# Gated cross-attention and FFN layer: kv stage reordered, products of x with 512 columns, last attention slots split from PSUM

## The chip, the cores and the metric

One Trainium2 chip. The kernel runs on all 8 cores, one batch element on each, with no traffic between them. The metric is the device time of the slowest core in microseconds.

## The reference

For each batch element (x and ctx are 256 x 1024, fp32):

```python
n1 = layernorm(x)                                  # no scale, no shift
q = n1 @ Wq.T                                      # 16 heads of 96
k, v = concat([ctx, n1]) @ Wk.T, ... @ Wv.T        # 512 keys, 4 kv heads of 96
x = x + tanh(g_xattn) * (softmax(q k^T / sqrt(96)) v) @ Wo.T
n2 = layernorm(x)
r = sum(top2(n2 @ gate_w))                         # one number per token
f = relu(n2 @ up_w)**2 @ down_w + ((n2 @ fc1_w) @ expert_w * r) @ fc2_w
x = x + tanh(g_ffn) * (layernorm(f) * gamma + beta)
```

## The kernel before

Every fp32 product is made of three matmuls in the fp32r type: an operand a is split in a_hi, its rounded copy, and a_lo = a - a_hi, and a product is hi x hi + hi x lo + lo x hi, accumulated in a PSUM bank (`split_product`, lines 966 to 968). So besides TensorE's matmuls all splits have to be made. ScalarE writes the hi parts (a copy with rounding, helper line 503), and the lo parts are a subtraction on GpSimd (helper line 657, from SBUF alone, since it doesn't reach PSUM) or VectorE (helper line 703).

The order of the work is written out by hand in `steps_main` (one list, STEPS, that all engines follow, each taking from it what is its part; VectorE's order is changed a little in `vector_steps`). RIDERS are steps that ride between the chunks of another step. `bank_plan` gives each job one of the 8 PSUM banks by lanes, in turn; a bank's job begins when the one before it has been read. The stages:

- **kv stage.** `kvA(kc)`, 8 chunks of the context: keys (3 tiles of 128 channels x 256 tokens, the weights stationary) and values (2 tiles of 128 tokens x 384 channels, the context stationary). Chunk weights (kvw) come in 384 KB units through 4 staging buffers w_st, so that unit 4 is loaded when unit 0 has been split. The context is loaded and split two chunks at a time (c_hi, c_lo). x is loaded in two row tiles, normalised on VectorE to xn and transposed on TensorE (`ln1T`, tile 0 after chunk 5, tile 1 after chunk 6) to x_hi and x_lo. Then `kB` (3 key tiles) and `vB` (2 value tiles) for the 256 tokens of x.
- **Attention.** Units of weights are 512 KB (128 x 1024): q0 to q11, then o0 to o11. They go through the 4 staging buffers in order and land in a ring of 4 hi/lo slots; `split_plan` says in which step a unit is split (one ring ahead of its use), EXTRA names units that get slots of their own outside the ring (o7, o8 and the last down unit). Slots 0 to 7 are (kv head, pair of query heads): `score(i, kt)` for 4 tiles of keys, `pv(i-1, kt)` of the slot before, and `max`/`maxT` of the next head group (the exact row maximum goes into the product as extra rows). For each score tile ScalarE writes exp into t32 and into p_hi, and GpSimd p_lo = t32 - p_hi. `sums(i)` and `weigh(i, j)` on VectorE (lines 845, 846 and 857 to 860) take the inverse of the softmax sum (a guess by ScalarE, refined) and scale the output into o32 in SBUF; `osplit(g)` splits a group of three tiles into o_hi and o_lo (128 x 768 on VectorE).
- **Output product.** `o(c)`, 12 chunks into 4 banks (oR); o0, o1 stand after slot 6, o2, o3 after slot 7, o4 to o6 behind pv(7). The last five chunks are held and done bank by bank (`oL`) so that residual, layer norm 2 (`variance`, `refine`, `normalise`, VectorE, lines 724 to 745) and transposes (`ln2T`) can follow.
- **FFN.** fc1, gate, latent, `exp(j)` (4 expert tiles) and `up(j)` (16 tiles). For a tile of up ScalarE writes relu into t32 (line 642), VectorE multiplies it with the bank (line 925) into t32, ScalarE copies to h_hi and VectorE makes h_lo. `down` has 20 chunks of 12 matmuls, the last four bank by bank, then layer norm 3 and the output. In step `down(2)` VectorE makes gamma and beta times the gate and adds beta to the rows (lines 935 to 938).

LO_DVE names the units whose lo part VectorE makes; all others are GpSimd's:

```python
LO_DVE = [U_KV, U_KV + 1] + [U_O + c for c in (3,5,8,10)] + [UNITS - 1]
```

SyncE issues all loads in unit order, each waiting for the lo split of the unit four before it.

## Time and profile before

| what | us |
|---|---|
| median of 3 runs (lowest, highest) | 316.22 (315.93, 316.86) |
| span of the profiled execution, core 1, the slowest | 312.6 |
| spans of the 8 cores | 307.7 to 312.6 |
| TensorE matmuls busy | 291.5 (93%), 1699 of them |
| GpSimd busy | 208.6 (67%) |
| VectorE busy | 182.6 (58%) |
| ScalarE busy | 163.9 (52%) |

The profile has no time of its own execution besides the span; the runs are timed from outside, and their median is 3.6 us above the span. Busy time of pipelined matmuls is modelled, so it says that TensorE had work and not that it was at its peak. The timeline gives for an instruction its start, its length, and in brackets how long its engine was idle before it and what released it. A row with "x3" merges three instructions. Matmuls overlap, so the time that one costs is the distance of starts, not its length.

### The profile page before, as it was taken

Reading aid. Unit: us, or ns where it says so; the run is one execution under the profiler, and the core shown is the slowest. Engines: PE = TensorE matmul, PEld = TensorE weight load, DVE = VectorE, ACT = ScalarE, POOL = GpSimd, SP = SyncE. Lnnn points to the kernel's source line nnn. Section 1 sums busy time; section 2 is a strip of 40 time slices with the busy share of each in tenths; the row PEclk is TensorE's granted clock in tenths of the full one; section 3 lists DMA queues with packets and bytes.
Section 4 is the critical chain, followed back from the end, with each engine's and each line's share of the span. In section 5 each row is a group of like instructions: output and inputs, shape, how many; then the busy total and the mean of one; then the engine's idle time right before and its main releaser. Section 6 shows DMA issues by size and latency. Waiting matters only on the chain.

```text
span 312.6 us, 4493 instructions; the slowest of 8 cores (307.7 to 312.6 us)
## 1 busy us (share of the span) xinstructions
PE 291.5 (93%) x1699; PEld 256.9 (82%) x1699; DVE 182.6 (58%) x270; ACT 163.9 (52%) x269; POOL 208.6 (67%) x108
## 2 busy tenths in 40 slices
PE   6988999999999879999957999999999999999991
PEld 6987999988988758788845778999999988888780
DVE  4598333854839966986994681487522289100366
ACT  3554926477687646879541314455565564334300
POOL 0573626689878856868768236186988899999700
PEclk9999999999999979999995999999999999999998
DMA  7994131422112212003558226234566555467203
GB/s 179 326 303 138 69 135 68 162 109 69 67 67 70 91 46 67 1 1 136 183 154 265 69 86 239 81 126 144 190 209 202 162 190 189 153 213 231 82 2 134
DMA packets 13494, 42.28 MB, mean 135 GB/s; under 512 B 1824, under 2 KB 3104, under 8 KB 13472
## 3 DMA queue, kind: packets, MB, share of 16 engines
q1 hardware_dynamic: 13184, 41.98, 40.8%
q8 instruction: 14, 0.23, 0.3%
q14 instruction: 8, 0.07, 0.1%
q10 hardware_dynamic: 288, 0.00, 0.0%
HBM read 40.93 MB, written 1.05 MB: 134 GB/s over the span
## 4 chain that ended last, share of the span: by engine, by line
PE 58%; DVE 19%; POOL 9%; DMA 6%; issue 2%; ACT 2%; SPq 1%; DVEq 0%; ACTq 0%
PE bank L966 13%; PE bank L967 13%; PE bank L968 13%; POOL w_lo L657 9%; DMA w_st<-in_w_down 3%; DMA c_st<-in_ctxT 3%; PE bank L1000 2%; PE bank L1153 2%; DVE neg_inv L846 2%; PE bank L1154 2%; PE bank L1155 2%; DVE o_lo L703 2%; PE bank L1168 2%; PE bank L1169 2%; PE bank L1167 2%
## 5 line engine op out<-in xcount | busy, mean ns | idle before, releaser
L657 POOL TENSOR_TENSOR w_lo<-w_st,w_hi 128x1024 fp32r<-128x1024 f32 x56 | 138.6, 2497 | 51.4 <-ACT w_hi L503 51.4
L503 ACT ACTIVATE w_hi<-w_st 128x1024 fp32r<-128x1024 f32 x59 | 61.9, 1055 | 27.4 <-DMA w_st<-in_w_down 15.2
L966 PE MATMUL bank<-x_hi,w_hi 128*128 128x256 f32 x224 | 63.9, 285 | 0.0
L967 PE MATMUL bank<-x_lo,w_hi 128*128 128x256 f32 x224 | 63.4, 283 | 0.0
L968 PE MATMUL bank<-x_hi,w_lo 128*128 128x256 f32 x224 | 63.4, 283 | 0.0
L657 POOL TENSOR_TENSOR p_lo<-t,p_hi 128x512 fp32r<-128x512 f32 x32 | 43.2, 1363 | 11.6 <-ACT p_hi L605 11.4
L967 PEld LDWEIGHTS bank<-x_lo,w_hi 128*128 128x128 f32 x224 | 42.9, 192 | 0.6
L966 PEld LDWEIGHTS bank<-x_hi,w_hi 128*128 128x128 f32 x224 | 43.0, 192 | 0.3
L968 PEld LDWEIGHTS bank<-x_hi,w_lo 128*128 128x128 f32 x224 | 42.9, 191 | 0.0
L829 DVE TENSOR_REDUCE row_max<-bank 128x1 f32<-128x512 f32 x32 | 21.6, 690 | 9.4 <-PE bank L1000 8.9
L602 ACT ACTIVATE t<-bank 128x512 f32<-128x512 f32 x32 | 19.1, 598 | 14.8 <-PE bank L1155 14.4
L966 PE MATMUL bank<-w_hi,h_hi 128*128 128x512 f32 x60 | 23.6, 393 | 0.3 <-POOL w_lo L657 0.3
L967 PE MATMUL bank<-w_lo,h_hi 128*128 128x512 f32 x60 | 23.4, 390 | 0.0
L968 PE MATMUL bank<-w_hi,h_lo 128*128 128x512 f32 x60 | 23.4, 390 | 0.0
L925 DVE SCALAR_TENSOR_TENSOR t<-bank,t 128x256 f32<-128x256 f32 x16 | 6.8, 425 | 27.8 <-ACT t L642 27.8
L703 DVE TENSOR_TENSOR extra_lo<-w_st,extra_hi 128x1024 fp32r<-128x1024 f32 x2 | 5.8, 2922 | 27.3 <-ACT extra_hi L503 27.3
L966 PE MATMUL bank<-w_hi,o_hi 128*128 128x512 f32 x40 | 16.6, 414 | 5.3 <-DVE o_lo L703 5.3
L657 POOL TENSOR_TENSOR kvw_lo<-w_st,kvw_hi 128x768 fp32r<-128x768 f32 x6 | 11.5, 1934 | 12.2 <-ACT kvw_hi L503 12.2
L605 ACT ACTIVATE p_hi<-bank 128x512 fp32r<-128x512 f32 x32 | 19.0, 593 | 0.0
L703 DVE TENSOR_TENSOR q_lo<-bank,q_hi 96x256 fp32r<-96x256 f32 (+1 forms) x24 | 10.2, 424 | 13.4 <-ACT q_hi L503 13.1
L503 ACT ACTIVATE q_hi<-bank 96x256 fp32r<-96x256 f32 (+1 forms) x24 | 9.1, 379 | 14.3 <-PE bank L968 14.2
L968 PE MATMUL bank<-w_hi,o_lo 128*128 128x512 f32 x40 | 16.3, 408 | 0.0
(166 smaller groups left out, 661.5 us busy)
## 6 DMA issues: line engine op xcount, KB each, us to landing
w_st<-in_w_down SPq DMA_DIRECT2D x20, 512.0 KB, 4.4
w_st<-in_w_up SPq DMA_DIRECT2D x16, 512.0 KB, 4.8
w_st<-in_w_q SPq DMA_DIRECT2D x12, 512.0 KB, 3.5
w_st<-in_w_o SPq DMA_DIRECT2D x12, 512.0 KB, 3.4
w_st<-in_w_kv SPq DMA_DIRECT2D x7, 384.0 KB, 6.9
w_st<-in_w_fc SPq DMA_DIRECT2D x4, 512.0 KB, 4.3
c_st<-in_ctxT SPq DMA_DIRECT2D x4, 256.0 KB, 7.3
rows<-in_x SPq DMA_DIRECT2D x2, 512.0 KB, 7.5
```

What stands on the lines that cost most here:

```text
L503: copy = lambda o, i_: nc.scalar.activation(o, i_, ACT.Copy)
L602: nc.scalar.activation(t32[:, k % TRING, :], bank[b][:, :], ACT.Exp, scale=SCALE)
L605: nc.scalar.activation(p_hi[:, k % PRING, :], bank[b][:, :], ACT.Exp, scale=SCALE).then_inc(read[b], 1)
L657: return nc.gpsimd.tensor_tensor(out_, x32, hi.bitcast(F32), ALU.subtract)
L703: return v_.tensor_tensor(out_, x32, hi.bitcast(F32), ALU.subtract)
L829: v_.reduce_max(row_max[:, tt * GROUP + h:tt * GROUP + h + 1], bank[b][:, :], AX.X).then_inc(read[b], 1)
L846: link(v_.scalar_tensor_tensor(inv, inv, 2.0, guess, ALU.subtract, ALU.mult))
L925: v_.scalar_tensor_tensor(tile, bank[b][:, 0:SEQ], 0.0, tile, ALU.max, ALU.mult).then_inc(read[b], 1)
L966: mm(out_, w, m, start=first, stop=False)
L967: mm(out_, w, ml, start=False, stop=False)
L968: return mm(out_, wl, m, start=False, stop=final)
L1000: mm(bank[b][:, :], q_hi[g % 2][0:HD, h, tt * P:(tt + 1) * P], k_hi[0:HD, g, :, :].rearrange("p c s -> p (c s)"), start=True, stop=True).t ...
```

## The change

**kv stage.** The context comes in five parts (1, 1, 2, 2, 2 chunks), units 4 to 7 have staging space of their own (kv_st), x(1) is loaded last. Chunk 0's key products of all three parts stand ahead of the value products, with transposes of the identity as fillers (FILL: 5, 4 and 5). Units 1 to 5 are split on ScalarE in two pieces, the key columns first, and on GpSimd units 2 to 7 in two pieces. Both ln1T of tile 0 stand after chunk 6, those of tile 1 ride in vB(0), which now comes ahead of kB; vB(1) stands last. The last context part is wholly split on VectorE.

**Products of x.** x_hi and x_lo lie in one tensor x_parts; keys of x (kB) and up use one matmul with 512 columns (w_hi with x_hi and x_lo side by side, into two halves of the bank) and one with 256 (w_lo with x_hi, into the first half). VectorE adds the halves: for kB in four small ops, for up with a reduce_sum into t32, ScalarE's relu goes back into the bank, VectorE's square too, and h_hi, h_lo are split from the bank.

**Attention.** sums work in the PSUM bank. Score tiles of slots 6 and 7 stay in their banks: exp in place, p_hi copied, p_lo on VectorE. o_lo of groups 0 to 2 moves to GpSimd. The last group is weighed in its banks and split from there. o3, o5, o8, o10 are GpSimd's; o4 and o5 get slots in x's region, o6 and o9 are EXTRA, and the o splits come earlier (O_SPLITS). fc splits are one step earlier.

**Layer norms.** ScalarE makes xn (Identity with scale and bias) for norms 1 and 2, and its Ln takes eps as bias, so one step on VectorE falls away. The gamma and beta work moves from down(2) to up(4), (6), (8), (10).

```diff
+FILL = {"value_hi": 5, "value_lo": 4, "chunk_1": 5}
-LO_DVE = [U_KV, U_KV + 1] + [U_O + c for c in (3,5,8,10)] + [UNITS - 1]
+LO_DVE = [U_KV, U_KV + 1, UNITS - 1]
...
-        s += [("ln1T", kc - (KC - 3), half) for half in range(2)] if KC - 3 <= kc < KC - 1 else []
-    s += [("kB", t) for t in range(HT)] + [("vB", tt) for tt in range(TT)]
+        s += [("ln1T", 0, half) for half in range(2)] if kc == KC - 2 else []
+    s += [("vB", 0)] + [("kB", t) for t in range(HT)] + [("vB", 1)]
...
-    lanes = {"kA": (0, 1, 2), "vA": (3, 4), "ln1T": (5, 6, 7, 5), "kB": (6, 7, 0), "vB": (1, 2),
+    lanes = {"kA": (0, 1, 2), "vA": (3, 4), "ln1T": (5, 6), "kB": (5, 6, 0), "vB": (7, 1),
...
+        if kind == "score" and j[1] >= SLOTS - 2:
+            kind, lane = "late score", (3, 4, 0, 1, 0, 1, 5, 0)
...
+C_PARTS = [(0, 1), (1, 2), (2, 4), (4, 6), (6, 8)]
+KEYS_FIRST = range(U_KV + 1, U_KV + 6)
+EARLY = [U_O + 4, U_O + 5]
+EXTRA = [U_O + 6, U_O + 9, UNITS - 1]
+FC1_SPLITS = {(0, 0): [U_FC1, U_FC1 + 1, U_FC1 + 2], (0, 1): [U_FC1 + 3]}
+O_SPLITS = {("score", 5, 1): [3], ("score", 5, 3): [4], ("score", 6, 1): [5], ("score", 6, 3): [6],
+            ("o", 1): [7], ("o", 2): [8], ("o", 3): [9, 10], ("o", 4): [11]}
...
+                    if k >= POOL_TILES:
+                        nc.scalar.activation(bank[b][:, :], bank[b][:, :], ACT.Exp, scale=SCALE).then_inc(p_exp, 1)
+                        prob_used(act, k - PRING)
+                        act.wait_ge(p_exp, k - POOL_TILES + 1)
+                        copy(p_hi[:, k % PRING, :], bank[b][:, :]).then_inc(p_hi_done, 1)
+                        continue
...
-                        b = when_full(act, s)
-                        if n >= TRING:
-                            act.wait_ge(t_ready, n - TRING + 1)
-                        nc.scalar.activation(t32[:, n % TRING, 0:SEQ], bank[b][:, 0:SEQ],
+                        b, _ = BANK[s]
+                        act.wait_ge(sum_done, s[1] + 1)
+                        nc.scalar.activation(bank[b][:, 0:SEQ], t32[:, n % TRING, 0:SEQ],
                                              ACT.Relu).then_inc(relu_done, 1)
...
-                    link(v_.tensor_tensor(inv, bank[b][HD:P, :], guess, ALU.mult))
-                    link(v_.scalar_tensor_tensor(inv, inv, 2.0, guess, ALU.subtract, ALU.mult))
+                    link(v_.tensor_tensor(bank[b][HD:P, :], bank[b][HD:P, :], guess, ALU.mult))
+                    link(v_.scalar_tensor_tensor(inv, bank[b][HD:P, :], 2.0, guess, ALU.subtract, ALU.mult))
...
+                        v_.reduce_sum(tile, bank[b][:, :].rearrange("p (a s) -> p s a", a=2),
+                                      AX.X).then_inc(sum_done, 1)
                     if waiting:
                         split_tile(waiting)
                     waiting = s
+                    if kind == "up":
+                        dve.wait_ge(relu_done, s[1] + 1)
+                        v_.scalar_tensor_tensor(bank[b][:, SEQ:2 * SEQ], tile, 0.0, bank[b][:, 0:SEQ], ALU.max,
+                                                ALU.mult).then_inc(square_done, 1)
+                        if s[1] == 4:
+                            dve.wait_ge(gb_loaded, 32)
+                            v_.tensor_scalar(gam[:, :], gam[:, :], tg[:, 1:2], None, ALU.mult)
+                        elif s[1] == 6:
+                            link(v_.tensor_scalar(bet[:, :], bet[:, :], tg[:, 1:2], None, ALU.mult))
+                        elif s[1] in (8, 10):
+                            tt = (s[1] - 8) // 2
+                            link(v_.tensor_tensor(rows[:, tt, :], rows[:, tt, :], bet[:, :], ALU.add))
...
+            def column_product(bank_, w, wl, parts, first, final):
+
+                mm(bank_.rearrange("p (a s) -> p a s", a=2), w, parts, start=first, stop=False)
+                return mm(bank_[:, 0:SEQ], wl, parts[:, 0, :], start=False, stop=final)
...
+                    if first:
+
+                        for part, (wp, cp) in enumerate(parts):
+                            if part == 0:
+                                pe.wait_ge(keys_hi, 1)
+                                pe.wait_ge(c_hi_done, 1)
+                            else:
+                                pe.wait_ge(c_ready if part == 1 else keys_lo, 1)
+                            for t in range(HT):
+                                mm(bank[BANK["kA", t][0]][:, 0:SEQ], wp[:, t * P:(t + 1) * P], cp[:, 0, :],
+                                   start=part == 0, stop=False)
+                        keep_busy(NBANK - 1, FILL["value_hi"])
+                        pe.wait_ge(w_hi_done, 1)
+                    for part, (wp, cp) in enumerate(parts):
                         start, stop = first and part == 0, final and part == 2
+                        if first and part == 2:
+                            keep_busy(NBANK - 1, FILL["value_lo"])
+                        elif kc == 1 and part == 0:
+                            keep_busy(NBANK - 1, FILL["chunk_1"])
```

## Rows read from the trace of the kernel before

**Rows 1.** Spans of the cores: us from first to last instruction, mean granted clock.

```profile
core 1: 312.6 us, clock 0.977
```

**Rows 2.** Timeline of TensorE, core 1: start us, us, instruction, [idle before <-releaser].

```profile
8.28 1.01 PE L1072 MATMUL bank<-kvw_hi,c_hi 128*128 128x384 f32 x2 [2.95 <-ACT kvw_hi L503]
...
29.06 0.63 PE L989 MATMUL bank<-ident,xn 128*128 128x128 f32 x4 [2.05 <-DVE x_lo L703]
...
108.08 0.50 PE L1153 MATMUL bank<-q_hi,k_hi 100*128 100x512 f32 x1 [0.80 <-DVE q_hi L834]
...
114.84 0.47 PE L1000 MATMUL bank<-k_hi,q_hi 96*128 96x512 f32 x1 [1.83 <-DVE row_max L829]
...
166.45 0.79 PE L966 MATMUL bank<-w_hi,o_hi 128*128 128x512 f32 x1 [5.26 <-DVE o_lo L703]
...
180.80 0.66 PE L989 MATMUL bank<-ident,xn 128*128 128x128 f32 x4 [0.96 <-DVE xn L745]
```

**Rows 3.** TensorE again, spacing of matmuls; last, the page's granted clock in 40 slices.

```profile
1.52 3.27 PE L980 MATMUL bank<-ident 128*128 128x128 f32 x15 [1.52 <-POOL ident L669]
...
31.65 0.28 PE L966 MATMUL bank<-x_hi,kvw_hi 128*128 128x256 f32 x1
...
40.27 0.34 PE L966 MATMUL bank<-kvw_hi,x_hi 128*128 128x384 f32 x1
...
48.59 0.28 PE L966 MATMUL bank<-x_hi,w_hi 128*128 128x256 f32 x1
...
143.34 0.40 PE L966 MATMUL bank<-w_hi,o_hi 128*128 128x512 f32 x1
...
148.79 0.39 PE L1167 MATMUL bank<-p_hi,v_hi 128*128 128x512 f32 x1
...
171.73 0.39 PE L966 MATMUL bank<-extra_hi,o_hi 128*128 128x512 f32 x1
...
PEclk9999999999999979999995999999999999999998
```

**Rows 4.** Timeline of the kv stage: ScalarE, then VectorE (last row).

```profile
9.15 0.84 ACT L503 ACTIVATE kvw_hi<-w_st 128x768 fp32r<-128x768 f32 x1 [0.92 <-DMA w_st<-in_w_kv]
...
18.41 0.85 ACT L503 ACTIVATE kvw_hi<-w_st 128x768 fp32r<-128x768 f32 x1 [3.09 <-DMA w_st<-in_w_kv]
...
29.73 0.60 ACT L503 ACTIVATE x_hi<-bank 128x512 fp32r<-128x512 f32 x1 [2.08 <-PE bank L989]
...
40.18 2.37 ACT L503 ACTIVATE k_hi<-bank 96x256 fp32r<-96x256 f32 x6
...
42.27 1.75 DVE L703 TENSOR_TENSOR k_lo<-bank,k_hi 96x256 fp32r<-96x256 f32 x4 [0.35 <-issue]
```

**Rows 5.** Timeline of VectorE, slots 2 to 4.

```profile
104.16 2.61 DVE L846 SCALAR_TENSOR_TENSOR neg_inv<-neg_inv,inv_guess 32x512 f32<-32x512 f32 x1
...
111.95 2.03 DVE L703 TENSOR_TENSOR o_lo<-o,o_hi 128x768 fp32r<-128x768 f32 x1
...
119.23 0.68 DVE L846 SCALAR_TENSOR_TENSOR neg_inv<-neg_inv,inv_guess 32x512 f32<-32x512 f32 x1
```

**Rows 6.** Timeline of GpSimd, slot 6.

```profile
129.45 5.50 POOL L657 TENSOR_TENSOR p_lo<-t,p_hi 128x512 fp32r<-128x512 f32 x4 [1.10 <-ACT p_hi L605]
```

**Rows 7.** Timeline of VectorE, second layer norm, tile 0.

```profile
177.61 3.13 DVE L745 TENSOR_SCALAR xn<-rows,mv,rstd 128x512 f32<-128x512 f32 x2
```

**Rows 8.** Timeline of ScalarE, GpSimd and VectorE, FFN; last, row_max in the costliest groups.

```profile
224.83 0.38 ACT L642 ACTIVATE t<-bank 128x256 f32<-128x256 f32 x1 [1.24 <-PE bank L968]
...
226.24 2.40 POOL L657 TENSOR_TENSOR w_lo<-w_st,w_hi 128x1024 fp32r<-128x1024 f32 x1 [0.23 <-ACT w_hi L503]
...
209.03 2.29 DVE L703 TENSOR_TENSOR moe_lo<-t,moe_hi 128x256 fp32r<-128x256 f32 x1
...
254.81 2.89 DVE L935 TENSOR_SCALAR gam<-gam,tg 128x1024 f32<-128x1024 f32 x1
...
L829 DVE TENSOR_REDUCE row_max<-bank 128x1 f32<-128x512 f32 x32 | 21.6, 690 | 9.4 <-PE bank L1000 8.9
```

More of the change, by code:

```diff
@@ L248, in split_plan @@
         u = unit_of(s)
-        if u is not None:
+        if s in O_SPLITS:
+            plan[s] += [U_O + c for c in O_SPLITS[s]]
+        elif u is not None and s[0] != "o":
             plan[s] += ahead(u)
-        if s == ("o", OT - HELD["o"] - RING):
-            plan[s] += EXTRA[:2]
-        elif s == ("down", DC - HELD["down"] - 1):
+        if s == ("down", DC - HELD["down"] - 1):
             plan[s] += EXTRA[2:]
@@ L742, in normalise @@
[L742 to L746 removed]
+                if n == len(C_PARTS) - 1:
+                    dve.wait_ge(c_loaded[n], 16)
+                    part = slice(*C_PARTS[n])
+                    v_.tensor_copy(c_hi[:, part, :], c_st[:, part, :]).then_inc(last_c_hi, 1)
+                    dve.wait_ge(last_c_hi, 1)
+                else:
+                    dve.wait_ge(c_hi_done, n + 1)
```

377 lines of the change are left out of this document (242 added, 135 removed).

## Prediction, on record before the changed kernel ran

> **What bounds the kernel now.** I read the cores first. Core 1 is the slowest, 312.6 us, and is the one profiled [rows 1]. The median of the runs, 316.22 us, is 3.6 us more than this span; I take these 3.6 us as unchanged, make the sum against the span, and subtract it from the median. The busy table has TensorE at 291.5 us of the span, so I listed its gaps next: the six that matter most are 0.80 to 5.26 us [rows 2]. Elsewhere it streams, so beside the gaps only its own instructions, the half clock, the start and the tail can give time. The other engines matter where they end a gap or will open one.
>
> **What a matmul costs.** 72 matmuls of 256 columns with their weight loads lie between 31.65 and 40.27, 0.120 us each; 24 of 512 columns between 143.34 and 148.79, 0.227 us each [rows 3]. After the 5.26 us gap 12 matmuls take 166.45 to 171.73, 0.440 us each: the row of granted clocks has 5 in the slice from 164 to 172 (the 22nd of 7.8 us), the 1.2 GHz level, so 5.28 us stand for 2.72.
>
> **1. The kv stage.** First matmuls wait for chunk 0's value columns until 8.28, run slowly to about 11, and two more gaps follow, the longer one 2.05; the next product starts at 31.65 [rows 2, 3]. The change finishes chunk 0's key parts first and fills waits with 5+4+5 transposes. Fifteen such take 3.27 us at the start [rows 3], 0.22 each, so the last nine cost 2.0 us. I still take 8.28 for the value columns (ctx now comes in smaller pieces but they are third in the queue as before): three parts of two 384-column matmuls at about 0.175, 1.05, and four fills, 0.87, end chunk 0 at 10.2; five fills bring chunk 1 to 11.3. Its weights land at 9.15 and are split by 10.0 [rows 4], so the filler and not the load sets this. From there a chunk is 6 x 3 matmuls, 2.12 us by 0.120 and 0.175: chunks 1 to 6 end at 24.0, the first two transposed halves at 24.9, chunk 7 at 27.0. The loads must keep up: w_kv(5) lands at 18.4 and is needed at 19.8 [rows 4]; staging space of their own lets 4 to 7 be issued without waiting for splits, which pays for x(0) being ahead. The value tile vB(0) needs only x tile 0, and the transposes of tile 1 (0.9 us) ride in it. The five second-half tiles took 31.65 to 48.59, 16.9 us; 24 times three 256-column matmuls become one of 512 and one of 256, 0.360 less 0.347, 0.3 in all. They end at 27.0+0.9+16.9-0.3 = 44.5 instead of 48.6: 4.0 saved. What is late next: q(0,0) now takes the bank of kB(0). ScalarE's list from the last x_hi (29.73) to the first k_hi of kB (40.18) [rows 4] moves with that x_hi to 31.55; without its waits it gets there at 41.8, then v_hi 0.5, k_hi 0.8 and four k_lo, 1.75 [rows 4], free the bank at 44.8 against 44.5. Cost 0.3 (0 to 1.0). **Sum 3.7**, bounds 0 (see the first rival) and 5.5 (fills that cost nothing).
>
> **2. Slots 3 to 5.** The gaps of 0.80 and 1.83 follow a VectorE chain: neg_inv with both inputs in SBUF takes 2.61 where the same op takes 0.68 when GpSimd rests, and o_lo adds 2.03 [rows 5]. The sum now stays in PSUM (0.69 by the other PSUM ops) and o_lo goes to GpSimd. That takes 3.9 off the chain, more than both gaps: 2.6. In return GpSimd's queue gets o_lo and the splits of o3 and o4 ahead of p_lo(5,1) and p_lo(5,3). From 119.6: three w_lo of 2.4 and four p_lo of 1.36 end at 132.2, and pv(5,3) wants its tile at 131.6. Cost 0.5 (0 to 2). **Sum 2.1.**
>
> **3. Slots 6, 7 and the last group.** The products of o(7) and o(8) run until 161.03, and the gap behind them ends with VectorE's o_lo [rows 2]; in its chain stand a neg_inv that is stretched again as in [rows 5], a split of o(10) and the o_lo of 768 columns. After the change neither the split nor SBUF inputs are in it. pv(7) starts at 148.79 with 12 matmuls [rows 3] and ends at 151.5; guess until 153.0; sums 0.7+0.7; six weigh ops of 0.42 (a k_lo op of the same size, a quarter of 1.75 [rows 4], has 0.44) to 157.0; two o_hi copies in 1.0, the second o_lo at 158.8. That is 2.2 us before 161.03, so the gap goes and the clock with it: 5.26+0.16 until the next matmul, and 2.56 of half clock: 8.0. The o4 to o11 splits are earlier on GpSimd; its eight p_lo (5.50 for four [rows 6]) pay for four w_lo from VectorE (9.6), and its three o_lo (5.8) fall where it idles. VectorE gets the eight p_lo at 0.69. Queued behind them: weigh 5 and later steps; waiting for them: o(0), whose banks 3 and 4 now hold scores (6,0), (6,1). By 133.3 and 134.0 against 133.0 and 134.0: cost 0.3 (0 to 1.5). **Sum 7.7**, bounds 2.5 (if only half the chain shortens) and 8.0.
>
> **4. Second layer norm.** The 0.96 gap waits for two contended xn ops, 3.13 us [rows 7]; ScalarE does them at 0.6 each. It comes after four fc splits in its queue, which end near 163, the statistics near 169. **Gain 1.0** (0 to 1.0); every later use has 0.4 us or more.
>
> **5. Up stage.** Per chunk the row spacings give 0.013 us; 128 chunks: 1.6. [...] Against it: relu now waits for VectorE's sum. A unit's path from full is 0.1 + reduce 0.69 + 0.1 + relu 0.38 + w_hi 1.05 + 0.1 + w_lo 2.40 = 4.8 [rows 8], and the unit that needs it starts 5.55 later: 0.7 us slack, before it was 1.85. At the start of the stage it does not hold: moe_lo (both inputs in SBUF) waits for GpSimd, 2.29 instead of 0.4 [rows 8]; from exp(0) on GpSimd holds the ports for 206.5 to 208.9, to 211.8 and to 214.6, one moe_lo slips into each pause, and the reduce of up(2), full at 212.7, starts behind them at about 215.0; relu, w_hi and w_lo follow, so that w_lo of up(5) ends at 219.7 and is wanted at 218.3: 1.4. The four gamma/beta/rows ops, 2.88 each under contention [rows 8], now stand in front of reduce(5), (7), (9), (11); most find GpSimd's pause. **Sum 1.6 less 1.5 = 0.1**; bounds -3 and +1.6. Writing PSUM from VectorE is nowhere in this trace: I take the read price (0.42 for 256 columns), bounds 0.3 and 0.85, inside the same range.
>
> **6. Rest.** Those four ops no longer slow GpSimd in the down stage, where TensorE waits once, briefly, for the last unit's low half, and one statistics step of 0.15 leaves the tail: **0.2** (0 to 0.4).
>
> Sum: 3.7+2.1+7.7+1.0+0.1+0.2 = 14.8, so 316.2-14.8 = **301.4 us**.
>
> **Rivals.** (a) The kv stage gives nothing: VectorE and ScalarE steps or shared loads come later, or the clock falls although the wait after the fills is only 1.2 us (about 2 us), since five more transfers are outstanding and small early pieces share with later ones. For it: the loads are already the releaser of the slow start [rows 2, 4]. Against: no byte is added. 305.1 us. (b) The up stage's short slack opens every few units: four SBUF-only ops and moe_lo each push w_lo behind by what they hold, 4 us more: 305.4. The Trainium skill's "SBUF — State Buffer", on the pair of ports that VectorE and GpSimd share, says that the one that starts second is blocked for the whole instruction; 2.29 against 0.4 agrees. (c) The end of the last group slips behind o(6) by half of what it was: 305 to 306. (d) Slower: the three VectorE ops of each up unit wait for GpSimd as moe_lo does. Two of them at 2.3 and one at 0.4 make 5.0 us per unit against 2.78; over 14 units that is 31 us, 332. It decides from 3.9 us of VectorE per unit on (1.1 us each over 14 units eats the 14.8). Against it: all three have an operand in PSUM, and such ops (row_max 0.690 mean [rows 8]) show no stretch. (e) The change does less than it says: the bank plan or semaphores could serialize a part, but its parts are separate, so this is (a) to (c).
>
> **Chances.** Forecast 0.74 (own range 298.4 to 304.4), (a) 0.10, (b) 0.08, (c) 0.04, (d) 0.03, all else 0.01. Range 298.4 to 307.0: below, the sum of the good bounds (5.5 and 8.0 in parts 1 and 3 and no waits would be 297.1, not all at once); above, (a) with one of (b) or (c). A measurement here tells 0.3%, 0.95 us, from no change. Faster 0.96, same 0.01, slower 0.03.
>
> **What would show it.** Right: no gap above 1 us at about 150 to 160, no 0.440 spacing there; vB(0) near 27; VectorE neg_inv at 0.7; pv(5,3) and up(5) with short waits on GpSimd. Wrong: the granted clock at 0.5 near 9 to 12; TensorE waiting on GpSimd's w_lo in many up units; reduce or square far above 0.7 and 0.42; q(0,0) waiting over 1 us. A time above 307 would mean that the up stage, not the gaps, sets the end.

## The result and the profile after

The changed kernel takes 301.36 us, the median of 4 runs, against 316.08 us for the kernel before in the same sitting: ratio 0.953, 95% interval 0.949 to 0.957. The prediction said 301.4, range 298.4 to 307.0. Here and below, runs in which the cores of a die show a lower granted clock and a longer time (here one of 329.07 us, two cores at 0.84) count in the medians and not in the ratios; without it the median is 300.79. The total is hit; which part gave what, and why, is another matter, and the experiments show that several of the prediction's reasons were wrong.

The cores of the changed kernel, each with its span and mean granted clock (core 1 is the one that the prediction's rows are from, core 2 is now the slowest and the profiled one):

```profile
core 1: 296.0 us, clock 0.995
...
core 2: 300.0 us, clock 0.994
```

The page of the changed kernel: span, busy row, granted clock in 40 slices, and where the chain of waits lies by engine.

```profile
span 300.0 us, 4235 instructions; the slowest of 8 cores (296.0 to 300.0 us)
...
PE 287.8 (96%) x1561; PEld 246.2 (82%) x1561; DVE 159.7 (53%) x288; ACT 170.0 (57%) x283; POOL 206.7 (69%) x113
...
PEclk9999999999999999999999999999999999999997
...
PE 78%; ACT 5%; DMA 4%; POOL 4%; DVE 4%; SPq 2%; issue 1%; DVEq 0%; ACTq 0%
```

TensorE is busy for 96% of the span instead of 93%, the slice at 0.5 has gone from the clock row [rows 3], and only the tail stays below full clock. The chain lies on TensorE for 78% and on DMA for 4%, which is the kv stage's. Of all gaps of TensorE on the 8 cores, none above 0.2 us is left behind the first product of q. All that remains lies in the kv stage. The timeline of TensorE on core 2 (start us, us, instruction, idle before it and its releaser), gaps of the kv stage, then the start of vB(0), and of q(0,0):

```profile
7.99 0.59 PE L1246 MATMUL bank<-kvw_hi,c_hi 128*128 128x384 f32 x2 [0.80 <-ACT kvw_hi L550]
...
13.12 0.60 PE L1237 MATMUL bank<-c_hi,kvw_hi 128*128 128x256 f32 x3 [0.61 <-ACT kvw_hi L550]
...
18.34 0.59 PE L1237 MATMUL bank<-c_hi,kvw_hi 128*128 128x256 f32 x3 [0.51 <-ACT kvw_hi L550]
...
21.54 0.59 PE L1237 MATMUL bank<-c_hi,kvw_hi 128*128 128x256 f32 x3 [0.60 <-ACT kvw_hi L550]
...
25.28 0.62 PE L1237 MATMUL bank<-c_lo,kvw_hi 128*128 128x256 f32 x3 [0.45 <-DVE c_lo L799]
...
29.79 0.34 PE L1108 MATMUL bank<-kvw_hi,x_parts 128*128 128x384 f32 x1
...
47.66 0.35 PE L1108 MATMUL bank<-x_parts,w_hi 128*128 128x256 f32 x1 [0.17 <-DVE k_lo L865]
```

On core 1 the same two starts come 3.7 us earlier, since fewer of its loads are late:

```profile
26.07 0.34 PE L1108 MATMUL bank<-kvw_hi,x_parts 128*128 128x384 f32 x1
...
43.98 0.36 PE L1108 MATMUL bank<-x_parts,w_hi 128*128 128x256 f32 x1 [0.17 <-DVE k_lo L865]
```

**Where the time went, on core 1.** From the starts of the first matmul of each stage in the two timelines of core 1 (the prediction's terms beside them):

| stretch | before | after | gained | predicted |
|---|---|---|---|---|
| start to q(0,0) | 48.59 | 43.98 | 4.6 | 3.7 |
| q(0,0) to o(0) | 83.73 | 80.84 | 2.9 | 2.1 |
| o(0) to the first transpose of layer norm 2 | 46.92 | 39.18 | 7.7 | 7.7 |
| from there to fc1 | 4.13 | 2.93 | 1.2 | 1.0 |
| fc1 to up(0) | 14.40 | 14.71 | -0.3 | 0 |
| up(0) to down(0) | 52.78 | 52.51 | 0.3 | 0.1 |
| down(0) to the end | 62.05 | 61.85 | 0.2 | 0.2 |
| span | 312.6 | 296.0 | 16.6 | 14.8 |

So core 1 gained 16.6 us, more than forecast, but the slowest core gained 12.6 only (312.6 to 300.0): the kv stage now ends between 43.98 and 47.66 on the 8 cores, and the rest of the kernel is alike on all of them (245.05 to 245.23 us from q(0,0) to the end of TensorE's work). The rest is the measure: each run of the changed kernel is 1.9 to 2.0 us above its slowest span, and the later runs of the kernel before are 1.7 to 2.5 above theirs, most of them under 2.0 (315.69 with 313.8, 313.76 with 312.0). By this, the 3.6 us that the prediction carried over from the median were some 2.0 of this kind and 1.6 of an execution faster than the median. That split is an estimate, since the profiled execution of the kernel before has no time of its own.

### The profile page after: what moved, and what is told of

It reads as the page before. It is cut to its first block, busy times and chain, and to the rows that moved or that the text cites. A ratio compares the mean times of both kernels' runs of the same rounds, so it can differ in the third digit from the quotient of the medians.

```text
span 300.0 us, 4235 instructions; the slowest of 8 cores (296.0 to 300.0 us)
## 1 busy us (share of the span) xinstructions
PE 287.8 (96%) x1561; PEld 246.2 (82%) x1561; DVE 159.7 (53%) x288; ACT 170.0 (57%) x283; POOL 206.7 (69%) x113
## 4 chain that ended last, share of the span: by engine, by line
PE 78%; ACT 5%; DMA 4%; POOL 4%; DVE 4%; SPq 2%; issue 1%; DVEq 0%; ACTq 0%
PE bank L1108 15%; PE bank L1110 14%; PE bank L1109 14%; PE bank L1114 10%; PE bank L1115 5%; DMA kv_st<-in_w_kv 4%; PE bank L1147 2%; PE bank L1338 2%; PE bank L1352 2%; PE bank L1339 2%; PE bank L1340 2%; PE bank L1353 2%; PE bank L1354 2%; POOL p_lo L742 2%; POOL w_lo L742 2%; ACT w_hi L550 1%
## 5 line engine op out<-in xcount | busy, mean ns | idle before, releaser
L1114 PE MATMUL bank<-x_parts,w_hi 128*128 128x512 f32 x128 | 45.8, 402 | 0.0
L1115 PE MATMUL bank<-x_parts,w_lo 128*128 128x256 f32 x128 | 35.9, 281 | 0.0
L742 POOL TENSOR_TENSOR p_lo<-t,p_hi 128x512 fp32r<-128x512 f32 x24 | 30.7, 1292 | 4.3 <-ACT p_hi L683 4.2
L1114 PEld LDWEIGHTS bank<-x_parts,w_hi 128*128 128x128 f32 x128 | 24.1, 188 | 6.1 <-POOL w_lo L742 0.3
L1108 PE MATMUL bank<-x_parts,w_hi 128*128 128x256 f32 x96 | 27.4, 286 | 0.2 <-DVE k_lo L865 0.2
L1109 PE MATMUL bank<-x_parts,w_hi 128*128 128x256 f32 x96 | 27.1, 282 | 0.0
L1110 PE MATMUL bank<-x_parts,w_lo 128*128 128x256 f32 x96 | 27.1, 282 | 0.0
L1115 PEld LDWEIGHTS bank<-x_parts,w_lo 128*128 128x128 f32 x128 | 24.2, 189 | 0.0
L799 DVE TENSOR_TENSOR extra_lo<-w_st,extra_hi 128x1024 fp32r<-128x1024 f32 x1 | 2.6, 2576 | 40.1 <-ACT extra_hi L550 40.1
L1108 PEld LDWEIGHTS bank<-x_parts,w_hi 128*128 128x128 f32 x96 | 18.3, 191 | 0.7 <-issue 0.5
L1109 PEld LDWEIGHTS bank<-x_parts,w_hi 128*128 128x128 f32 x96 | 18.3, 191 | 0.6
L726 ACT ACTIVATE bank<-t 128x256 f32<-128x256 f32 x16 | 6.2, 389 | 21.8 <-DVE t L1065 21.8
L1110 PEld LDWEIGHTS bank<-x_parts,w_lo 128*128 128x128 f32 x96 | 18.3, 191 | 0.0
L680 ACT ACTIVATE t<-bank 128x512 f32<-128x512 f32 x24 | 14.4, 598 | 6.4 <-PE bank L1340 6.2
L1065 DVE TENSOR_REDUCE t<-bank 128x256 f32<-128x512 f32 x16 | 11.1, 691 | 12.6 <-PE bank L1115 12.5
```

Source lines behind the costliest of these rows:

```text
L680: nc.scalar.activation(t32[:, k % TRING, :], bank[b][:, :], ACT.Exp, scale=SCALE)
L726: nc.scalar.activation(bank[b][:, 0:SEQ], t32[:, n % TRING, 0:SEQ], ACT.Relu).then_inc(relu_done, 1)
L742: return nc.gpsimd.tensor_tensor(out_, x32, hi.bitcast(F32), ALU.subtract)
L1065: v_.reduce_sum(tile, bank[b][:, :].rearrange("p (a s) -> p s a", a=2), AX.X).then_inc(sum_done, 1)
L1108: mm(out_, w, m, start=first, stop=False)
L1109: mm(out_, w, ml, start=False, stop=False)
```

## The experiments

The experiments ran in three sittings, each with its own runs of the kernel before. Single runs of that kernel lie between 311.2 and 316.9 us, and 4.6 us apart within one sitting, so ratios that differ by less than 0.5% are not told apart here. Such differences I read from the trace, as the distance between two marks on every core.

**e1, no fillers.**

```diff
-FILL = {"value_hi": 5, "value_lo": 4, "chunk_1": 5}
+FILL = {"value_hi": 0, "value_lo": 0, "chunk_1": 0}
```

> The changed kernel with no filler transposes (FILL 0, 0, 0). By my sum they cost 0.22 us each, 3.1 us in all, and 2.0 of it on the path of a core whose loads are in time: chunk 1 would start up to 2 us earlier, and the first product of q too, if the loads allow. Theory A (the loads set the pace from chunk 1 on, the fillers only fill a wait): the gaps in front of chunk 0's value columns, of its low part and of chunk 1 grow by what the fillers took, the start of q(0,0) moves by less than 0.5 us on every core, ratio 0.951 to 0.955 as for the changed kernel. Theory B (the fillers keep TensorE's clock): the granted clock falls to about 0.6 between 8 and 12 us as in the kernel before, q(0,0) is 1 to 2 us later, ratio 0.957 to 0.960. Theory C (fillers are on the path): q(0,0) 1 to 2 us earlier, ratio 0.947 to 0.950.

299.86 us, ratio 0.953 (0.947 to 0.959). q(0,0) starts at 43.58 to 45.67, 44.5 on average; kernels with the fillers have averages of 44.6 (e11), 44.7 (e5) and 45.5 (the changed kernel, e2). On core 0 the clock did fall; busy time of each engine in that stretch, then granted clock, DMA share and GB/s, for cores 0 and 1:

Core 0:

```profile
8.00:12.00 4.00, 3.56 (x13) 3.24 (x14) 2.45 (x4) 3.00 (x7) 0.63 (x1) 0.59 1.02 315
```

Core 1:

```profile
8.00:12.00 4.00, 3.08 (x20) 2.50 (x20) 1.56 (x2) 2.51 (x5) 0.47 (x1) 1.00 0.94 304
```

Yet core 0 reaches q(0,0) at 44.79, beside 44.19 on core 1. From 8.45 on it has no gap above 0.2 us, while the other cores still wait 0.3 to 1.8 us in all after 12.5: the slow matmuls stand where those waits would be. Chunk 1 on core 1, in the changed kernel behind its fillers and in e1 without them:

Changed kernel:

```profile
9.09 0.61 PE L1237 MATMUL bank<-c_hi,kvw_hi 128*128 128x256 f32 x3
```

e1:

```profile
9.10 0.59 PE L1237 MATMUL bank<-c_hi,kvw_hi 128*128 128x256 f32 x3 [0.78 <-ACT kvw_hi L550]
```

Without fillers it starts no earlier and waits for the split of its weights instead. Over the 8 cores it moves from 9.6 to 9.2 on average, and the start of chunk 2 (12.3 and 11.9) is the same as with fillers in e5 (11.9). Theory A holds as far as these starts can tell: the loads and their splits set the pace, and the fillers stand in waits. Theory B's fall of the clock happens on one core in eight and leaves it 0.6 us behind core 1; for theory C the start would have to move by more than it wanders.

**e12, only the first five fillers.**

```diff
-FILL = {"value_hi": 5, "value_lo": 4, "chunk_1": 5}
+FILL = {"value_hi": 5, "value_lo": 0, "chunk_1": 0}
```

> The changed kernel with only the first five fillers, those ahead of chunk 0's value columns. Without any, the mean span over the cores fell by 0.5 us, and one core in the profiled execution had a granted clock of 0.59 between 8 and 12 us. Theory A (the longest wait is the one ahead of the value columns; where it is filled the clock holds, and the other nine fillers cost 0 to 2 us on cores whose loads are early): mean span 0.3 to 0.8 us below the changed kernel, no granted clock below 0.95 in the first 20 us on any core, ratio of the medians 0.950 to 0.953. Theory B (loads set the pace on the slowest core anyway): no difference that can be told.

300.42 us, ratio 0.957 (0.952 to 0.963); q(0,0) at 44.14 to 46.76. The mean span over the cores was 296.99 in its runs against 297.46 for the changed kernel and 296.98 without fillers, and no core's clock fell. That is within theory A's 0.3 to 0.8, but e5, with all fillers, has 297.00, and q(0,0) alone wanders by as much between kernels that share the kv stage. So the verdict is theory B, no difference that can be told.

**e2, loads of q held back.**

```diff
+            sp.wait_ge(x_loaded[1], 16)
             for u in range(U_Q, UNITS):
                 load_unit(u)
```

> The changed kernel, but SyncE issues the loads of the q units only once x tile 1 has landed. In the changed kernel the first of them is issued at 11.7 us, while x tile 1 and chunk 7 land at about 22 to 26. Theory A (q loads take bandwidth from the kv loads): by 24 us the slowest core moved 6.9 MB, of which 5.3 MB are the kv stage's; without the other 1.6 MB the last kv loads land 2 to 4 us earlier, the gaps after 15 us (0.5, 0.6 and 0.45 on the slowest core) shrink, q(0,0) starts at 45.5 to 46.5 instead of 47.7 on the slowest core, and the time falls by 1 to 2 us: ratio 0.947 to 0.950. Theory B (the q loads are queued behind the kv loads and take only what these leave): q(0,0) within 0.5 us of before, ratio 0.953. Theory C: q units come too late, TensorE waits for them after 44 us, time up by 1 us or more.

300.22 us, ratio 0.953 (0.946 to 0.961). q(0,0) starts at 44.45 to 47.09, gaps of 1.20, 1.04 and 0.93 near 21 us remain on three cores. Theory B: q(0,0) starts at 45.5 on average, as in the changed kernel. So neither the fillers nor the loads behind make the slow cores slow; why a core's kv loads come late in one execution and not in the next stays open.

**e3, the 512-column matmul as two of 256.**

```diff
-                mm(bank_.rearrange("p (a s) -> p a s", a=2), w, parts, start=first, stop=False)
+                mm(bank_[:, 0:SEQ], w, parts[:, 0, :], start=first, stop=False)
+                mm(bank_[:, SEQ:2 * SEQ], w, parts[:, 1, :], start=False, stop=False)
```

> The changed kernel, but the matmul of 512 columns in keys of x and up is two of 256 columns with the same weights into the two halves of the bank; everything after it is as in the changed kernel. By the rows (three of 256 columns at 0.120 us against 0.2355+0.118 as measured in the changed kernel) a unit of up takes 2.88 instead of 2.83 us, 16 units 0.8 us more and the three key tiles 0.3 us more: ratio 0.955 to 0.958. If a matmul of 256 columns cost 0.107 + 0.0025 as columns over the clock plus a small fixed part, a unit would take 2.63 and the change could not be seen or would be a gain.

300.86 us, ratio 0.956 (0.951 to 0.961). The timeline of TensorE in up, first the changed kernel (core 1), then, in a second fence, e3 (core 5):

```profile
225.67 0.40 PE L1114 MATMUL bank<-x_parts,w_hi 128*128 128x512 f32 x1
...
225.91 0.28 PE L1115 MATMUL bank<-x_parts,w_lo 128*128 128x256 f32 x1
...
226.02 0.40 PE L1114 MATMUL bank<-x_parts,w_hi 128*128 128x512 f32 x1
```

```profile
225.75 0.28 PE L1114 MATMUL bank<-x_parts,w_hi 128*128 128x256 f32 x1
...
225.99 0.28 PE L1116 MATMUL bank<-x_parts,w_lo 128*128 128x256 f32 x1
...
226.11 0.28 PE L1114 MATMUL bank<-x_parts,w_hi 128*128 128x256 f32 x1
```

A chunk takes 0.354 us in the one (225.67 to 226.02) and 0.360 in the other, a unit 2.83 and 2.88, the stretch from up(0) to down(0) 52.5 and 53.2. The wide matmul gives 0.006 us per chunk, 0.8 us over the stage, half of what the prediction took (0.347 per chunk, from the spacing of 0.227 in a stream of 512-column matmuls; between matmuls of 256 columns it is 0.236). The Trainium skill's "TensorE: Matmul & The Clock Gate", section "Back-to-back issue gap", gives columns/2.4 ns plus 2.5 ns for the isolated matmul at full clock. By that figure the two forms are estimated at 0.325 and 0.328 us; the traces, where matmuls follow each other in a stream, have 0.03 more at both.

**e4, the kernel before with the sums in PSUM.**

```diff
-                    link(v_.tensor_tensor(inv, bank[b][HD:P, :], guess, ALU.mult))
-                    link(v_.scalar_tensor_tensor(inv, inv, 2.0, guess, ALU.subtract, ALU.mult))
+                    link(v_.tensor_tensor(bank[b][HD:P, :], bank[b][HD:P, :], guess, ALU.mult))
+                    link(v_.scalar_tensor_tensor(inv, bank[b][HD:P, :], 2.0, guess, ALU.subtract, ALU.mult))
```

> The kernel before with one part of the change: the two ops that refine the inverse of the softmax sum work in the PSUM bank instead of on two SBUF inputs. Theory A (GpSimd stretches the op with two SBUF inputs from 0.69 to 2.6 us, and this chain ends the gaps of TensorE): neg_inv takes 0.69 in every slot, the gap of 0.80 goes, that of 1.83 falls to between 0 and 1.2 since o_lo on VectorE is still stretched, and the gap ahead of the last group falls by 1.9: 5.26 to 3.4 on cores 1 and 6, 2.5 to 0.6 on the others. Span of the slowest core 3.5 to 5 us shorter, ratio 0.984 to 0.989. Theory B (the stretch only moves to the next op with SBUF inputs, o_lo or the split of a weight): gaps as before within 0.5 us, ratio 0.997 to 1.003.

309.04 us, ratio 0.982 (0.974 to 0.989): two lines bring some 6 of the 14.7 us (3 to 8 by the interval). VectorE on core 2, the op that took 2.61 and the o_lo that took 2.03 before [rows 5]:

```profile
103.96 0.69 DVE L846 SCALAR_TENSOR_TENSOR neg_inv<-bank,inv_guess 32x512 f32<-32x512 f32 x1
...
109.83 0.96 DVE L703 TENSOR_TENSOR o_lo<-o,o_hi 128x768 fp32r<-128x768 f32 x1
...
158.27 2.48 DVE L703 TENSOR_TENSOR o_lo<-o,o_hi 128x768 fp32r<-128x768 f32 x1 [1.00 <-ACT o_hi L503]
```

Theory A for the first two gaps, and more of it: earlier by 2, o_lo at 109.83 starts in a pause of GpSimd and takes 0.96 (GpSimd's next op then takes 2.02 instead of 1.29), so the gap of 1.83 goes wholly. Ahead of the last group 2.4 to 3.2 us of gap stay on every core, on six of them with half clock behind it, where theory A had 0.6 to 3.4. This is no less than the kernel before had on six of its cores (2.3 to 2.7); what is missing are the 5.26 and 5.34 of its cores 1 and 6. From q(0,0) to the end of TensorE's work the cores take 250.4 us on average, and the six without the long gap took 254.1 before. ScalarE, GpSimd and TensorE there:

ScalarE:

```profile
156.44 1.06 ACT L503 ACTIVATE w_hi<-w_st 128x1024 fp32r<-128x1024 f32 x1 [1.52 <-DMA w_st<-in_w_o]
...
157.41 0.82 ACT L503 ACTIVATE o_hi<-o 128x768 fp32r<-128x768 f32 x1
```

GpSimd:

```profile
157.59 2.36 POOL L657 TENSOR_TENSOR w_lo<-w_st,w_hi 128x1024 fp32r<-128x1024 f32 x1 [1.66 <-ACT w_hi L503]
```

TensorE:

```profile
160.81 0.50 PE L966 MATMUL bank<-w_hi,o_hi 128*128 128x512 f32 x1 [2.81 <-DVE o_lo L703]
```

The weighing is done by 156.0. But ScalarE's hi part of o11 waits for its load until 156.44 and stands ahead of o_hi, which comes 1.4 us late and hands over just when GpSimd starts on o11's low part. VectorE's o_lo then takes 2.48 instead of 0.96. Together 2.9 us, about the gap of 2.81.

**e10, the kernel before with o_lo on GpSimd** for groups 0 to 2.

```diff
-                elif kind == "osplit":
+                elif s == ("osplit", KV - 1):
...
+                if s[0] == "osplit" and s[1] < KV - 1:
+                    g = s[1]
+                    pool.wait_ge(o_hi_done, g + 1)
+                    part = (slice(None), slice(HT * g, HT * (g + 1)), slice(None))
+                    lo(o_lo[part], o32[part], o_hi[part]).then_inc(o_ready, 1)
```

> The kernel before with another part of the change alone: o_lo of head groups 0 to 2 on GpSimd, the sums still with SBUF inputs. By my sum it takes 2.03 us off the chain that ends the gap of 1.83. Theory A: that gap goes, the one of 0.80 stays, the last group's 5.26 and 2.5 stay: 1.8 us less, ratio 0.992 to 0.996. Theory B (the stretched neg_inv alone decides, as the run with the sums from PSUM suggests, where o_lo fell to 0.96 on VectorE too): GpSimd's longer queue stretches neg_inv further, gaps as before or larger, ratio 0.998 to 1.006.

309.81 us, ratio 0.987 (0.979 to 0.995). The gap of 1.83 is gone on all 8 cores, that of 0.80 is there on all; neg_inv still takes 2.61. So the gap of 1.83 has two covers, and either part of the change takes it away alone. This is theory A, but it also had the 5.26 stay, and the ratio lies below its 0.992 (the interval reaches 0.995). Ahead of the last group every core has 2.3 to 3.2 us here, none 5.3, though the sums still have their SBUF inputs. From q(0,0) to the end it takes 251.0 us on average, 3.1 less than on the six cores before. The metric is the slowest core, and in the trace of the kernel before two cores out of eight had the long gap: a good part of what e4 and e10 gain over it is that no core has it. Whether o_lo on GpSimd removes it or it failed to happen in this execution stays open.

**e7, the changed kernel with the sums back in SBUF.**

```diff
-                    link(v_.tensor_tensor(bank[b][HD:P, :], bank[b][HD:P, :], guess, ALU.mult))
-                    link(v_.scalar_tensor_tensor(inv, bank[b][HD:P, :], 2.0, guess, ALU.subtract, ALU.mult))
+                    link(v_.tensor_tensor(inv, bank[b][HD:P, :], guess, ALU.mult))
+                    link(v_.scalar_tensor_tensor(inv, inv, 2.0, guess, ALU.subtract, ALU.mult))
```

> The changed kernel with the one undoing that the run on the kernel before made alone: the sums' refinement has two SBUF inputs again. Theory A (the stretched op ends the gaps of slots 2 to 4 whatever else is changed): neg_inv 2.0 to 2.7 us in most slots, the gaps of about 0.8 and up to 1.8 us ahead of the head groups' scores are back, 1.5 to 3 us in all, none ahead of the last group (slack 2.2), ratio 0.958 to 0.963. Theory B (o_lo on GpSimd has already taken enough off VectorE): no gap above 0.3 us, ratio 0.953.

308.32 us, ratio 0.980 (0.974 to 0.986): 7 us slower than the changed kernel, more than either theory. The gap of 0.80 is back, and on every core one of 4.05 to 4.09 ahead of o(0), of which neither theory spoke. VectorE, GpSimd and TensorE on core 2, then the windows of four microseconds (granted clock third from the end):

VectorE:

```profile
124.24 0.69 DVE L968 TENSOR_TENSOR neg_inv<-bank,inv_guess 32x512 f32<-32x512 f32 x1
...
124.97 5.03 DVE L969 SCALAR_TENSOR_TENSOR neg_inv<-neg_inv,inv_guess 32x512 f32<-32x512 f32 x1
...
130.03 2.08 DVE L995 SCALAR_TENSOR_TENSOR o<-bank,neg_inv 32x512 f32<-32x512 f32 x3
...
132.14 2.48 DVE L799 TENSOR_TENSOR p_lo<-bank,p_hi 128x512 fp32r<-128x512 f32 x4
```

GpSimd:

```profile
123.44 2.42 POOL L742 TENSOR_TENSOR early_lo<-w_st,early_hi 128x1024 fp32r<-128x1024 f32 x1
...
125.83 1.27 POOL L742 TENSOR_TENSOR p_lo<-t,p_hi 128x512 fp32r<-128x512 f32 x1
...
127.07 2.38 POOL L742 TENSOR_TENSOR early_lo<-w_st,early_hi 128x1024 fp32r<-128x1024 f32 x1
...
129.42 2.79 POOL L742 TENSOR_TENSOR extra_lo<-w_st,extra_hi 128x1024 fp32r<-128x1024 f32 x1
```

TensorE:

```profile
132.88 0.80 PE L1108 MATMUL bank<-w_hi,o_hi 128*128 128x512 f32 x1 [4.07 <-DVE p_lo L799]
```

Windows:

```profile
132.00:136.00 4.00, 3.12 (x7) 2.51 (x8) 3.90 (x7) 0.61 (x1) 2.03 (x2) 0.50 0.45 151
```

One op of 0.68 us took 5.03, and 5.00 to 5.02 on the other cores. It began beside a GpSimd op and got through neither at the end of that one (125.86) nor of the next (127.10); it ended 0.55 us behind the end of the third (129.45). GpSimd's queue was full and each op followed the last without a pause. Behind it on VectorE stand three weigh ops and the low parts of the late score tiles, and o(0) waits for the banks of those tiles: the place that the prediction named under part 3, at 4 us where it had 0.3. In the changed kernel this coupling is harmless only because of the two lines of e4.

**e5, e6, e9: the last group.** e5 weighs it into o32 and splits it from SBUF as before:

```diff
-                    if g == KV - 1 and i % 2 == 0:
-                        v_.scalar_tensor_tensor(pair[r], pair[r], -1.0, inv, ALU.mult, ALU.mult)
-                        continue
-                    if g == KV - 1:
+                    if False:
...
-                    for m, (i, t, n) in enumerate(LAST_O):
-                        b, _ = BANK["pv", i]
-                        dve.wait_ge(o_hi_done, KV + m)
-                        lo(o_lo[:, t:t + n, :], bank[b][:, 0:n * SEQ].rearrange("p (t s) -> p t s", t=n),
-                           o_hi[:, t:t + n, :]).then_inc(read[b], 1)
+                    lo(o_lo[part], o32[part], o_hi[part]).then_inc(o_last, 1)
```

e6 gives four low parts back to VectorE, and e9 has both edits:

```diff
-LO_DVE = [U_KV, U_KV + 1, UNITS - 1]
+LO_DVE = [U_KV, U_KV + 1] + [U_O + c for c in (3, 5, 8, 10)] + [UNITS - 1]
```

> The changed kernel, but the last group of heads is weighed into o32 in SBUF and split from there in one op of 768 columns, as in the kernel before (sums still in PSUM, weights split on GpSimd, late score tiles on VectorE). On the slowest core of the changed kernel the weighing ends at 153.8 and the last chunks are wanted at 157.1. Theory A (the chain was long because of what stood in it, not because of where the output lies): o_hi 0.85, then o_lo 0.96 when GpSimd rests and up to 2.5 when it works: it ends at 155.7 to 157.2, so at most 0.3 us of gap and no half clock, ratio 0.952 to 0.955. Theory B (splitting from PSUM is what took the gap away): a gap of 1.5 us or more ahead of the last group and half clock behind it, 3 to 5 us more, ratio 0.962 to 0.970.

> The changed kernel, but VectorE again makes the low parts of o3, o5, o8 and o10. Two of them, at 2.0 to 3.4 us each while GpSimd works, stand ahead of the sums of slot 7. Theory A (this is what made the last chain late): VectorE idles 4.0 us ahead of those sums in the changed kernel, two splits take 4 to 6, so the chain starts 0 to 2 us later against a slack of 2.2: gap 0 to 0.5; and the late score tiles wait behind o5's split: 0 to 1 us in slot 6. Ratio 0.953 to 0.957. Theory B (these splits cost the last group most of its 5.3 us): gap of 2 us or more and half clock, ratio above 0.962.

> The changed kernel with the undoings of e5 and e6 together: last group weighed in SBUF and split in one op, low parts of o3, o5, o8, o10 on VectorE. Each alone left no gap ahead of the last group. Theory A (there are two covers for one delay, and the slack of 2.2 us holds for either): together they take 0 to 2 us for the splits and 0.3 to 1.8 us for the stretched o_lo, so a gap of 0 to 1.5 us, slots 5 and 6 as in e6: ratio 0.962 to 0.968. Theory B (these two are what is missing in the kernel before with sums from PSUM, which kept a gap of 2.4 to 3.2): a gap of 2.4 us or more and half clock behind it, ratio 0.972 or more. Theory C: no gap, ratio as e6 within 0.001; then it was the earlier splits or the late score tiles on VectorE that took it away.

e5: 300.28 us, ratio 0.958 (0.954 to 0.961), no gap behind q(0,0) on any core. From the end of pv(7) to the first transpose it takes 19.6 us on every core, as in the changed kernel. Theory A: the new weighing in PSUM gives nothing that can be seen by itself. e6: 301.85 us, ratio 0.963 (0.959 to 0.966). Gaps of 0.62, 0.37 and 0.77 ahead of a maxT and within o(0) and o(1), on all cores, 1.9 us in all from q(0,0) to the end of pv(7), and none ahead of the last group: theory A for the last group, while the earlier gaps put the ratio above its 0.957. e9: 301.86 us, ratio 0.962 (0.955 to 0.970), gaps as in e6 and none ahead of the last group: theory C. ScalarE and VectorE there, core 5:

ScalarE:

```profile
149.49 1.06 ACT L551 ACTIVATE w_hi<-w_st 128x1024 fp32r<-128x1024 f32 x1
...
154.20 0.85 ACT L551 ACTIVATE o_hi<-o 128x768 fp32r<-128x768 f32 x1 [3.65 <-DVE o L989]
```

VectorE:

```profile
153.74 0.42 DVE L989 SCALAR_TENSOR_TENSOR o<-bank,neg_inv 32x256 f32<-32x256 f32 x1
...
155.08 0.96 DVE L793 TENSOR_TENSOR o_lo<-o,o_hi 128x768 fp32r<-128x768 f32 x1 [0.91 <-ACT o_hi L551]
```

Beside e4's rows these show what is left as a reason. o11's hi part is made at 149.49, ahead of the weighing (from 151.6 on) instead of behind it, because the o units are loaded and split earlier (O_SPLITS, EARLY, EXTRA); o_hi follows the last weigh op at once, GpSimd rests from 153.0 to 156.1, and o_lo of 768 columns takes 0.96. That the earlier splits are the cause is read from these rows and is not shown: a kernel with them alone was not run. A rival is as open, the one that e9's theory C names beside them. The p_lo of slots 6 and 7 are VectorE's in e9 and in the changed kernel, 8 ops of 1.3 to 1.4 us less for GpSimd, and this too can be why GpSimd rests when o_lo comes. It would explain o_lo's 1.5 us and not o_hi's 1.4.

**e8, gamma and beta back in down(2).**

```diff
-                        if s[1] == 4:
...
+                elif kind == "down" and s[1] == 2:
+                    dve.wait_ge(gb_loaded, 32)
+                    v_.tensor_scalar(gam[:, :], gam[:, :], tg[:, 1:2], None, ALU.mult)
+                    link(v_.tensor_scalar(bet[:, :], bet[:, :], tg[:, 1:2], None, ALU.mult))
+                    for tt in range(TT):
+                        op = v_.tensor_tensor(rows[:, tt, :], rows[:, tt, :], bet[:, :], ALU.add)
+                    link(op)
```

> The changed kernel with the four gamma, beta and rows ops back in down(2). By my sum they cost up to 1.5 us of waits in the up stage together with moe_lo, and their move gave 0.2 us in the down stage. In the changed kernel's trace they take 0.8 to 1.5 us each and TensorE waits 0.13 and 0.10 us behind them in two units of up. Theory A: up units of 2.95 and 2.92 become 2.83, 0.2 us gained, and at most 0.3 lost in the down stage: ratio unchanged within 0.001. Theory B (stretched to 2.9 each while GpSimd works, they make GpSimd late for the last unit): 0.5 to 1 us more in the down stage.

301.33 us, ratio 0.961 (0.957 to 0.965). Up units 4 and 5 stay at 2.94 and 2.93: the four ops cost the up stage nothing, against theory A. From down(0) to the last matmul it takes 55.9 us against 55.0, theory B. VectorE and TensorE on core 3:

VectorE:

```profile
242.35 2.88 DVE L1079 TENSOR_SCALAR bet<-bet,tg 128x1024 f32<-128x1024 f32 x1
...
245.27 6.66 DVE L1081 TENSOR_TENSOR rows<-rows,bet 128x1024 f32<-128x1024 f32 x2
```

TensorE:

```profile
254.33 0.47 PE L1107 MATMUL bank<-w_hi,h_hi 128*128 128x512 f32 x1 [0.33 <-POOL w_lo L742]
```

Two ops that took 1.4 and 1.5 us in the up stage of the changed kernel take 6.66 here beside GpSimd, which in return is late with a weight's low part. Within the changed kernel their place is worth 0.9 us. In the kernel before they stood in down(2) too, and the same stretch took 55.2 us on seven cores and 55.7 on the eighth, so of the whole change the down stage gained 0.3 only.

**e11, the second layer norm's xn on VectorE.**

```diff
-                    normalise(TT + s[1])
+                    guess_rstd(s[1])
...
                         inverse(tt)
+                        for k in range(2):
+                            cols = slice(k * HALF, (k + 1) * HALF)
+                            v_.tensor_scalar(xn[:, tt, cols], rows[:, tt, cols], mv[:, tt, 0:1], rstd[:, tt:tt + 1],
+                                             ALU.subtract, ALU.mult).then_inc(xn_ready, 1)
```

> The changed kernel with xn of the second layer norm on VectorE again (two SBUF to SBUF ops, 3.1 us for both in the kernel before). Theory A: the gap of 0.96 ahead of the transposes of tile 0 is back, and the step from the first transposes to fc1 takes 4.1 instead of 2.9 us: 1.0 to 1.2 us more, ratio 0.957. Theory B (GpSimd rests there in the changed kernel, since fc's low parts are made earlier, so VectorE's ops take 0.5 each): no gap above 0.2 us, ratio unchanged.

299.81 us, ratio 0.956 (0.949 to 0.962). No gap at the first transposes on any core: theory B. VectorE, core 6, the op that took 3.13 before [rows 7]:

```profile
164.89 1.00 DVE L1031 TENSOR_SCALAR xn<-rows,mv,rstd 128x512 f32<-128x512 f32 x2
```

It takes 1.00 us for two, since fc's low parts are made one step earlier and GpSimd has finished them; ScalarE needs 1.52 for the same. From fc1 to up(0) it takes 14.4 us against 14.7, on every core: ScalarE's xn of tile 1 is what the changed kernel loses there. These 0.3 us are seen in the trace and too little for the ratios. So by its trace e11 is 0.3 us faster than the changed kernel.

## Why the prediction was right, and where not

- **Bound.** Right: the gaps of TensorE were the time to be had, and they are gone.
- **Part 1, kv stage, 3.7.** The reordering does close most of the gaps; the size fits a core whose loads are in time (4.6) and not the one that counts. vB(0) was put at 27.0 and starts at 26.07 on core 1, 29.79 on core 2. The step that failed is "so the filler and not the load sets this": by e1 and e12 the loads and their splits do. Its starting point was off as well: the value columns, put at 8.28 as on core 1 before, start at 6.4 to 8.0, and chunk 1, put at 11.3, at 9.1 to 10.5. Waits of up to 2.2 us behind it, for which the sum had nothing, took this back on some cores. On average over the cores q(0,0) moved from 47.9 to 45.5, 2.4 us; the wait for the bank of kB(0) is 0.17 where 0.3 was put. The clock did not fall, with rival (a) half true: the loads give part of the gain back.
- **Part 2, 2.1.** Both gaps went, 2.9 gained. That the 3.9 us add up was wrong: e4 and e10 each close the longer gap alone. pv(5,3) starts 0.3 us late where 0.5 was put.
- **Part 3, 7.7.** The sum is met, the reasons are not. e5 takes weighing and splitting from PSUM out at no cost, e6 the VectorE splits at no cost for this gap. The sums, which the prediction put first, do not close the gap: with them alone 2.4 to 3.2 us stay (e4), as on six of the eight cores before. What closes the rest is by the rows of e4 and e9 o11's earlier hi part, or the load taken off GpSimd by the late score tiles, and stays open between them. The 5.26 was also what only two of the eight cores had (last section). From the end of pv(7) to the first transpose these two took 27.4 to 27.6 us, the other six 22.2 to 24.2, and all take 19.6 now, so for most cores this part was worth 2.6 to 4.6. o(0)'s wait was put at 0.3 and shows no gap, but e7 has 4 us at that place.
- **Part 4, 1.0.** 1.2 gained; the reason, ScalarE, was wrong. GpSimd's rest did it (e11), and ScalarE's xn, at 0.8 each where 0.6 was put, cost 0.3 further on.
- **Part 5, 1.6 less 1.5.** Two errors that cancel. The wide matmul gives 0.8. The stall at the start of the stage is 0.2 instead of 1.4 (units of 2.95 and 2.92 instead of 2.83; e8 clears the gamma ops of it), and a wait of 0.3 for lat_lo ahead of exp(0) was missed. Rivals (b) and (d) did not happen: reduce takes 0.69, square 0.43, in every unit.
- **Part 6, 0.2.** Met on core 1 (62.05 to 61.85). By e8 the ops would cost 0.9 in down(2) of the changed kernel.
- **The offset.** 3.6 us taken as fixed, 1.9 to 2.0 measured. On the slowest core the parts gave 2.2 less than the sum, and 1.6 of that came back here. The close total is partly luck.

## What to carry to other kernels

Before counting an op on VectorE at its usual price, ask which of its inputs lie in PSUM and how full GpSimd's queue is at that time: here one operand's place was worth some 6 us in one kernel and 7 in the other. A gap can have two covers or two causes; undo each part alone and two together before saying which one paid. When the gaps behind a stage are closed, the slowest core is chosen by what varies between cores, so read the stage's end on all of them, not on the one that was slowest before.
